# The projection stage of a state-space layer taken in pairs of batches, with fewer evacuations on ScalarE

### What is the reference?

```python
x = x + attn(layernorm(x))          # convolution, cumprod, cumsum, gates
def ffn(x):                         # x = layernorm(x), then:
    xn = (x - mu) * rsqrt(var + LN_EPS) * ln_gamma + ln_beta
    w_q = clip(round(weight / (beta + EPS)), -1.0, 1.0)
    gamma = max(abs(xn))            # over everything
    xq = clip(xn * QB / gamma, -QB + EPS, QB - EPS)
    return (xq @ w_q) * (gamma * beta / QB)
x = x + ffn(layernorm(x))
```

### What does the change do?

With 32 batches, `EVAC_ON_ACT` goes from batches 2, 3, 7, 11, 15, 19, 23 and 27 to 2, 3, 7, 15 and 23. VectorE's loop takes two batches per turn: two clips, two adds, two evacuations. ScalarE's loop takes two per turn as well, with batch 5 normalised ahead of the loop. The loops of TensorE and GpSimd stay as they are.

```diff
-        EVAC_ON_ACT = [2, 3] + list(range(7, B - 3, 4))
+        EVAC_ON_ACT = [2, 3] + list(range(7, B - 3, 8))
...
             normalise(4)
-            for s in range(B):
+            normalise(5)
+            for s in range(0, B, 2):
                 split_hi(s)
-                normalise(s + 5)
+                split_hi(s + 1)
                 evacuate(s + 4)
+                normalise(s + 6)
+                evacuate(s + 5)
+                normalise(s + 7)
...
-            for s in range(B + 2):
+            for s in range(0, B + 2, 2):
                 clip(s)
+                clip(s + 1)
                 finish(s - 2)
+                finish(s - 1)
                 evacuate(s + 4)
+                evacuate(s + 5)
```

### What does the profiler show before the change?

The page is one execution under the profiler, slowest core; times in us unless marked ns, Lnnn a source line. Parts: engine busy times, 40 slices in busy tenths (PEclk is TensorE's granted clock), DMA queues, the critical chain, the costliest instruction groups (busy, mean ns, idle before and its releaser), DMA issues. The chain is left out here.

```text
span 1286.6 us, 20188 instructions
## 1 busy us (share of the span) xinstructions
PE 1219.5 (95%) x6113; PEld 1016.3 (79%) x6113; DVE 1250.0 (97%) x2027; ACT 934.8 (73%) x1558; POOL 553.9 (43%) x529
## 2 busy tenths in 40 slices
PE   8899999999999999999999999999999999958776
PEld 6688888888888888888888888888888888747775
DVE  7999999999999999999999999999999999979998
ACT  6767777777777777777777777777777776657884
POOL 3534433434434443443344344344434433326666
PEclk9999999999999999999999999999999999988999
DMA  6112211112222212222121222222122111135874
GB/s 181 50 50 66 67 57 58 54 59 62 61 61 62 63 51 66 65 65 65 53 61 53 61 61 61 61 62 60 54 65 65 49 50 60 40 116 168 278 263 162
DMA packets 102438, 101.95 MB, mean 79 GB/s; under 512 B 12032, under 2 KB 93952, under 8 KB 102400
## 3 DMA queue, kind: packets, MB, share of 16 engines
q1 hardware_dynamic: 102400, 101.50, 25.8%
HBM read 53.09 MB, written 32.63 MB: 67 GB/s over the span
## 5 line engine op out<-in xcount | busy, mean ns | idle before, releaser
L1334 POOL TENSOR_TENSOR h_lo<-temps,h_hi 128x512 fp32r<-128x512 f32 x128 | 216.4, 1700 | 213.6 <-ACT h_hi L665 213.6
L1342 POOL TENSOR_TENSOR z_lo<-z_buf,z_hi 128x512 fp32r<-128x512 f32 x64 | 82.0, 1300 | 226.6 <-ACT z_hi L740 226.6
L986 DVE TENSOR_TENSOR_SCAN temps<-temps 128x512 f32<-128x512 f32 x128 | 165.6, 1293 | 0.0
L1006 DVE TENSOR_TENSOR_SCAN temps<-temps 128x512 f32<-128x512 f32 x128 | 154.9, 1210 | 0.0
L657 ACT ACTIVATE temps<-temps 128x512 f32<-128x512 f32 x128 | 80.6, 630 | 60.1 <-DVE temps L986 57.2
L651 ACT ACTIVATE temps<-temps 128x512 f32<-128x512 f32 x128 | 77.1, 627 | 64.0 <-DVE temps L961 64.0
L1320 POOL TENSOR_SCALAR x_tmp<-x_mv 128x4 f32<-128x4 f32 x32 | 27.4, 858 | 200.2 <-DVE x_mv L1102 200.2
L485 PE MATMUL misc_banks<-h_hi,C_hi 128*128 128x512 f32 x256 | 103.2, 403 | 7.4 <-POOL h_lo L1334 7.4
L408 PE MATMUL hidden_banks<-xs_hi,dl_hi 128*128 128x512 f32 x256 | 101.2, 396 | 6.5 <-DVE xs_lo L1062 4.6
L665 ACT ACTIVATE h_hi<-temps 128x512 fp32r<-128x512 f32 x128 | 77.0, 625 | 36.3 <-DVE temps L1006 36.3
L410 PE MATMUL hidden_banks<-xs_hi,dl_lo 128*128 128x512 f32 x256 | 101.7, 397 | 0.0
(11 more groups left out here) (216 smaller groups left out, 3839.9 us busy)
## 6 DMA issues: line engine op xcount, KB each, us to landing
x_in<-x SPq DMA_DIRECT2D x128, 128.0 KB, 2.6
x_res<-x SPq DMA_DIRECT2D x32, 512.0 KB, 3.3
x_scratch<-x SPq DMA_DIRECT2D x30, 516.0 KB, 2.7
xn<-x_in SPq DMA_DIRECT2D x480, 32.0 KB, 1.9
temps<-x_scratch SPq DMA_DIRECT2D x12, 516.0 KB, 4.5
out<-temps SPq DMA_DIRECT2D x12, 512.0 KB, 3.2
out<-x SPq DMA_DIRECT2D x6, 512.0 KB, 3.1
runs<-x_scratch SPq DMA_DIRECT2D x4, 516.0 KB, 4.2
```

The costliest lines, as they stand in the source:

```text
L986: dve.tensor_tensor_scan(out=cumul[:, j % 2, :], data0=delta[:, j % 2, :], data1=delta[:, j % 2, :], initial=0.0, op0=ALU.add, op1=ALU.byp ...
L1006: dve.tensor_tensor_scan(out=hsum[:, j % 2, :], data0=gated[:, j % 2, :], data1=gated[:, j % 2, :], initial=0.0, op0=ALU.add, op1=ALU.bypa ...
L1334: pool.tensor_tensor(h_lo[:, r, j, :], hsum[:, j % 2, :], h_hi[:, r, j, :].bitcast(F32), ALU.subtract).then_inc(g_hlo, 1)
L1342: pool.tensor_tensor(z_lo[:, m, :], z_buf[:, m, :], z_hi[:, m, :].bitcast(F32), ALU.subtract).then_inc(g_zlo, 1)
```

### How long did it take before?

| | before |
|---|---|
| time, median of three | 1289.13 us |
| time of the profiled execution | 1288.4 us |
| its span | 1286.6 us |
| VectorE busy in the span | 1250.0 us (97%) |
| TensorE busy | 1219.5 us (95%) |
| ScalarE busy | 934.8 us (73%) |
| GpSimd busy | 553.9 us (43%) |
| VectorE, ScalarE, GpSimd, TensorE busy from 1200 to 1220 us | 20.00, 17.77, 13.75, 15.77 us |
| first clip of the stage starts at | 1159.31 us |

### What did the forecast say?

VectorE was taken to set the pace over the last 130 us; from 1289.1 us, 5 gained in batches 4 to 27 (87 against 92.2) and about 1 at the end gave 1283 us, between 1277 and 1296.

### Faster or slower?

The edit hardly moved the run time (-0.39%).

The changed kernel took 1285.04 us (median of seven runs, 1283.02 to 1285.25) against 1289.13 (1287.58 to 1291.75): a ratio of 0.9961, with a 95% interval of 0.995 to 0.9972. It is faster by 4.1 us. The profiled execution took 1285.16 us, its span 1283.3.

A forecast was written before the change was run, and what follows sets the result against it.

The forecast's parts named there:

- The forecast of the pair: VectorE's turn of two batches: fourth clip starts just ahead of GpSimd's first subtraction, so a pair costs 7.38 us, against 7.69.
- GpSimd would go ahead of the fourth clip: Strongest opposing case: each of 14 pairs waits about 1.1 us, giving 1298 us, or 1293 if some lose; slower: 0.26.
- An evacuation on ScalarE saves 1.44 us and costs 2.05 in slow clips: Old order, per four batches: VectorE is spared a 1.44 us evacuation, but two clip pairs meeting GpSimd lose 2.05 us.
- The middle stretch: Batches 4 to 27: 87 us after the change, against six periods of 15.37 = 92.2 before, so 5 us gained.
- The end: Last part of the stage, where clips stand closer: about 1 us more gained.

### Why was the prediction right in the middle and wrong at the end?

**The main cause.** A clip, which reads and writes SBUF, takes 0.54 us alone and up to 1.6 us when GpSimd is subtracting; the adds and evacuations, which take an input from PSUM, keep their 1.40 and 1.52 us for a pair. With GpSimd's subtraction cut from 512 to 32 columns, all 64 clips of the old kernel took 0.53 to 0.55 us and the time fell from 1288.9 to 1275.8 us (one run); 8.5 of these 13 us came from batches 4 to 27. The change, which takes two batches per turn, gains because the four clips in a row are over, or the last is under way, when GpSimd starts. With the loops in pairs alone the kernel took 1283.8 us (ratio 0.9963), as fast as with the whole change (0.9961); with the fewer evacuations on ScalarE alone it took 1287.2 (0.9986).

The Trainium skill, in SBUF — State Buffer, section Who interferes with whom, states that VectorE and GpSimd share a pair of SBUF ports, that a `tensor_scalar` between SBUF tiles can run in a mode that uses this pair too, that whichever engine issues first then holds it for its whole instruction, and that VectorE instructions with at most one SBUF input outside such modes do not contend. This case's traces agree on who contends: 0.54 against up to 1.6 us for the clips, no change for the adds and evacuations. Which of two goes first when their records start 0.04 us apart is another matter (last section).

**The forecast of the pair: right.** The prediction had the fourth clip start just ahead of GpSimd and a turn of two batches at 7.38 us; it measured 7.34 in seven of the twelve turns of batches 4 to 27, and GpSimd was the one that waited wherever the two met in these. The prediction feared that GpSimd would go ahead of the fourth clip in each of 14 turns, at 1.1 us each. In one turn it did, and that turn took 8.44 us, 1.1 more. The margin was thin, and luck has a part: the fourth clip's record starts 0.04 us ahead of GpSimd's (the prediction had 0.01), and with pairs alone it lost in six of twelve turns, every one in which the two met.

**An evacuation on ScalarE saves 1.44 us and costs 2.05 in slow clips: right for the old order.** Taking three away in the old order gained 1.7 us, where 3 x 0.61 = 1.8 follows. In pairs an evacuation on ScalarE saves a little: 0.8 us in the changed kernel (13.87 us for the short turn and the next, against 14.68 for two full ones), and 0.3 with pairs alone (14.35), where the short turn also loses its fourth clip. There are two such evacuations in batches 4 to 27 with the whole change and five with pairs alone, so both save some 1.6 us in all: the three that moved back to VectorE brought nothing beside the pairs, 87.48 us with pairs alone and 87.52 with both.

**The middle stretch: a little undersized.** The prediction put 92.2 us before (six periods of four batches, 15.37 each) and 87 after, a gain of 5. Measured were 93.62 and 87.52, a gain of 6.1. The old stretch was mis-sized: batches 4 to 27 hold the slow clips of six periods, twelve batches, but only five of the evacuations that ScalarE takes over, as the first lies just ahead; 92.2 + 1.44 = 93.66. The gain adds up: of the 6 x 2.05 = 12.3 us in slow clips 2.4 are left (1.1 in the turn that lost, 0.64 behind each of the two short turns), the three evacuations moved back cost 4.3, and the other 0.5 is that a clip pair takes 0.91 us in place of 0.93.

**The end: the step that failed.** The prediction added about 1 us gained at the end, "where clips stand closer". Measured from the clip of batch 28 on were 20.0 us before, 21.5 after in the profile, and 20.0 when TensorE's last waits were filled with idle transposes and its clock did not fall: no gain at best, and 1.5 us lost in executions like the profiled one. Standing close is what failed there. From batch 28 on nothing is left to evacuate, and the turn of batches 28 and 29 lasts 4.46 us, less than GpSimd's four subtractions (5.1 us without waits), so the last four clips, those of batches 30 and 31, fell among the subtractions and took 5.53 us in place of 1.83. The add behind them came late, TensorE waited 2.39 us until it was over, and the granted clock was at 0.51 soon after (the level of 1.2 GHz); 16 matmuls then stepped by 0.21 us in place of 0.12, which is 16 x 0.09 = 1.4 us. The start of the stage, up to batch 4, which the prediction left out of its sum, cost 0.4 more, as in the second turn the clips met GpSimd and took 2.12 and 2.93 us for a pair.

The stage came out at -6.1 + 1.5 + 0.4 = -4.2 us, and the medians at -4.1, where the prediction had -6. That these two agree is in part chance: the old kernel's profiled execution was 0.7 us below its median. A second comparison of the same two kernels gave 1288.06 and 1283.2, a ratio of 0.9953: 4.9 us. The profiled span shows -3.3, since the changed kernel's first clip came 0.9 us later in its profile (1160.18 against 1159.31). The same changed kernel had it at 1159.90 in another profile, so part of this differs from one execution to the next; its cause stays open.

### What carries over to other kernels?

Read the length of each instruction by its place in the turn, not its mean: a clip of 0.54 us that takes three times as long in some places names what it meets. Where two engines exclude each other in turn, group the short instructions of one so that the other's long ones begin after them, and check that the group fits where the loop runs out of other work. An engine that helps out can cost more than it takes over (1.44 us saved, 2.05 lost), when it shifts a third engine into the way.

### What did the runs show of the hardware that was not expected?

- **Records 0.04 us apart do not tell who goes first.** In the turn of 8.44 us the fourth clip's record starts at 1183.01 and GpSimd's at 1183.05, and the clip waited (1.61 us); in the next turn they start at 1191.42 and 1191.46, and GpSimd waited. What the turns that lost have in common is their start: in the changed kernel the lost turn began at 1181.61, while GpSimd's last subtraction ran until 1181.89, and the six lost turns with pairs alone also began 0.27 to 0.29 us before it ended; the eight turns of the changed kernel in which the fourth clip met GpSimd and went first had all begun after it. The same turn lost in all four profiles of this order. How that decides it stays open.
- **Two engines with instructions in hand took turns.** At the end of the changed kernel four clips and GpSimd's subtractions went one by one in turn: the four clips took 1.34 to 1.51 us each in place of 0.54, and the four subtractions that came behind a clip 1.45 to 1.47 in place of 1.26.
- **The clock fell near the end in four of the eight profiles, but not in the same place.** It was 0.51 from 1274.5 to 1278.0 us in the changed kernel, on the last projections, where it costs 1.5 us, and much the same in its second profile; 0.50 from 1268.0 to 1270.6 with pairs alone, and from 1265.7 to 1268.8 with only the last of TensorE's waits filled, on projections with time to spare, where the end was not longer (20.1 and 20.2 us). Each fall came within 1.3 us of the end of a wait of TensorE of 2.39 to 3.90 us, though not after every such wait. It did not fall before the last matmul with every wait filled, nor in the three kernels that take one batch per turn, where the longest wait from 1258 us on was 1.74 us. Which of the timed runs it hit was not seen, as those have no trace.
